# A two-layer transformer kernel: GpSimd adds the second self block's gated output, and two small changes of order

## The chip, the cores and the metric

The kernel runs on one core of a Trainium2 chip. The metric is the device time of one execution in microseconds (us), as a median over runs. The engines are TensorE (PE, matmul; PEld is its weight load), VectorE (DVE), ScalarE (ACT), GpSimd (POOL) and SyncE (SP, which issues most DMAs).

## What is computed

x has 16 sequences of 64 tokens and 128 features. Two layers follow one another, each with three blocks: self attention, cross attention to a context, and a feed-forward block. In layer 0 the normalised input of each block is scaled and shifted by a condition; queries and keys are rotated. In layer 1 only the self and the feed-forward block are modulated, and the outputs of these two are multiplied by a gate before they are added to x:

```python
shift_a, scale_a, gate_a, shift_m, scale_m, gate_m = jnp.split(c_proj, 6, axis=-1)
x_norm = modulate(_ln(x), shift_a, scale_a)
qkv = x_norm @ W_qkv + b_qkv
...
attn_out = attn_out @ W_proj + b_proj
x = x + gate_a[:, None] * attn_out
...
q_c = _ln(x) @ W_qc + b_qc
...
x = x + c_attn_out
x_norm2 = modulate(_ln(x), shift_m, scale_m)
h = jax.nn.gelu(x_norm2 @ W_mlp1 + b_mlp1)
h = h @ W_mlp2 + b_mlp2
x = x + gate_m[:, None] * h
```

Attention has 16 heads of 8 features. Everything is fp32.

## The kernel before

x stays on the chip as 8 tiles of 128 rows, each a pair of sequences. The work is a line of 48 items, g = 8 * block + pair, over the blocks SELF0, CROSS0, FFN0, SELF1 (g = 24 to 31), CROSS1 (32 to 39) and FFN1 (40 to 47). Every engine runs its own program over the same steps t (`for t in steps()`), written out by hand, and in step t each part works on an item at a fixed distance, so the blocks flow into one another without a barrier. Semaphores that count finished items tie the engines together. An engine does its instructions strictly in the order of its program, so a wait holds up all that stands behind it.

What the engines do in step t, in the order of their programs, as far as it matters here:

- **TensorE**: take_maxima(t-4) (L1019, subtracts the maxima that came by DMA into `flat`), turn_input(t) (L933, transposes z), block_output(t-6) (L900, into VY_ps), project(t-1) (L900, q, k, v into QK_ps), turn_output(t-5) (L1048), scores(t-2) (L1006), weigh_values(t-4) (L900 into O_ps; it waits for `o_ready`, the copy oT of the item before).
- **ScalarE**: exponentials(t-4) (L591, P), modulate(t) (L533; L522 for CROSS1), add_qk_bias(t-1) (L552, qkT), copy_output(t-5) (L600, oT; waits for turn_output(t-5)), place_v(t-1) (L567), gelu (L612). In two steps of a feed-forward block VectorE modulates, and for the last two items of each attention run it copies the output (L809).
- **VectorE**: column_maxima(t-3) (L769, mk), invert_sums and divide (L792, L801), join_maxima(t-3) (L779, mx), gate_output(t-6) (L836, gy, for SELF1 and FFN1, into one of two buffers), add_residual(t-6) (L845, x), normalise(t+1) (L716, z; waits for GpSimd's rstd), statistics(t+2) (L703 stats, L705 mv, L707 var; waits until x of the item eight before is added).
- **GpSimd**: spread_q(t-2) (L432, QM, two instructions), invert_deviation(t+1) (L438, rstd), add_bias(t-2) (L462, adds the output bias to x).
- **SyncE**: one DMA of the joined maxima per attention item (L394, `flat<-mx`), and the stores of x at the end.

add_residual ends with `x_ready` up by one; statistics, the output stores, and some of TensorE's products wait for a count of it. In steps 30 to 37 the added item is of SELF1 (g = 24 to 31), and statistics(t+2) is of the same pair. In step 26 statistics(28) is left out, and step 27 does it ahead of normalise(28), because the pair 28 needs it; statistics(29) then follows after normalise(28).

Of the kernel before, what the change touches and what calls it, by code (L numbers as in the profile page):

```python
# [23 lines left out]
ALU = mybir.AluOpType  # L24
# [6 lines left out]
PAIRS = B // 2  # L31
# [114 lines left out]
def build(nc, x_d, ctx_d, ctxT_d, condT_d, w_d, lnw_d, wmod_d, vec_d, row_d, const_d, few_d, out_d):  # L146
    with ExitStack() as stack:
# [130 lines left out]
        gated = sem("gated")  # L278
# [11 lines left out]
        def kind(g):  # L290
            return KINDS[g // PAIRS]
# [4 lines left out]
        def valid(g):  # L296
            return 0 <= g < N_ITEMS

        def attn(g):
            return valid(g) and kind(g) in ATTN  # L300
# [4 lines left out]
        def wait(eng, signal, count):  # L305

            if count > 0:
                eng.wait_ge(signal, count)
# [28 lines left out]
        def scaled(g):  # L337

            return 2 <= g < FFN0 * PAIRS

        def copied_by_vector(g):

            return attn(g) and (ffn(g + 1) or ffn(g + 2))

        def modulated_by_vector(g):

            return ffn(g) and g % PAIRS in (3, 4)
# [55 lines left out]
        @block.gpsimd  # L403
        def _(pool):

            nc.gpsimd.memset(VM[:], 0.0).then_inc(zeroed, 1)
            nc.gpsimd.memset(minus_half[:], -0.5).then_inc(zeroed, 1)
            pool.wait_ge(zeroed, 2)
            for h2 in range(2):
                for b in range(2):  # L410
                    at = 64 * h2
                    nc.gpsimd.memset(VM[at:at + 64, :, b, :, VC * h2 + HD:VC * h2 + VC], 1.0).then_inc(den_set, 1)
            pool.wait_ge(den_set, 4)

            hp_mask = const[:, C_HP:C_HP + 4].unsqueeze(2).broadcast_to([128, 4, S])

            def spread_q(g):

                a = attention_index(g)
                if a == 0:  # L420
                    pool.wait_ge(loaded["const"], 16)

                wait(pool, s_done, a - 2)
                if g == SELF1 * PAIRS + 2:
                    wait(pool, mx_ready, 2 * (a - 1))
                if kind(g) in ROPE:
                    wait(pool, qk_summed, rope_index(g) + 1)
                else:
                    wait(pool, q_copied, plain_index(g) + 1)
                for b in range(2):  # L430
                    q = qkT[:, a % 3, 0, b, :].unsqueeze(1).broadcast_to([128, 4, S])
                    nc.gpsimd.tensor_tensor(QM[:, a % 3, b], q, hp_mask, ALU.mult).then_inc(qm_ready, 1)  # L432

            def invert_deviation(g):

                wait(pool, z_ready, g - 1)
                wait(pool, var_done, g + 1)
                nc.gpsimd.tensor_tensor(rstd[:, g % 2:g % 2 + 1], var[:, g % 2:g % 2 + 1], minus_half[:],  # L438
                                        ALU.pow).then_inc(rstd_done, 1)
                if scaled(g):  # L440
                    pool.wait_ge(rstd_done, g + 1)
                    nc.gpsimd.tensor_scalar(shift[:, g % 2:g % 2 + 1], mv[:, g % 2, 0:1], rstd[:, g % 2:g % 2 + 1], -1.0,
                                            ALU.mult, ALU.mult).then_inc(shift_ready, 1)

            def invert_context_deviations():

                pool.wait_ge(ctx_var_done, 1)
                nc.gpsimd.tensor_tensor(ctx_rstd[:], ctx_var[:], minus_half[:].broadcast_to([128, PAIRS]), ALU.pow).then_inc(ctx_rstd_done, 1)

            def add_bias(g):  # L450

                p, n = g % PAIRS, biased_before(g)
                if n == 0:
                    pool.wait_ge(loaded["bias"], 16)
                wait(pool, z_ready, g + 1)
                if kind(g) in (SELF1, FFN1):
                    m = 0 if kind(g) == SELF1 else 1
                    pool.wait_ge(gate_loaded[m], 32)
                    bias = gate_rep[:, m, p, 1]
                else:  # L460
                    bias = bias_rep[:, BIASES[kind(g)]]
                nc.gpsimd.tensor_tensor(x[:, p], x[:, p], bias, ALU.add).then_inc(biased, 1)  # L462

            def set_context_ones():

                pool.wait_ge(rstd_done, 2)
                pool.wait_ge(ctx_zeroed, 1)
                for h2 in range(2):
                    for b in range(2):
                        at = 64 * h2  # L470
                        nc.gpsimd.memset(ctx_VM[at:at + 64, :, b, :, VC * h2 + HD:VC * h2 + VC], 1.0).then_inc(ctx_den_set, 1)
                pool.wait_ge(ctx_den_set, 4)

            for t in steps():
                if attn(t - 2):
                    spread_q(t - 2)
                if valid(t + 1):
                    invert_deviation(t + 1)
                if t == 0:
                    set_context_ones()  # L480
                if t == CONTEXT_STEP + 4:
                    invert_context_deviations()
                if valid(t - 2) and kind(t - 2) in BIASES:
                    add_bias(t - 2)

        @block.scalar
        def _(act):
# [128 lines left out]
            for t in steps():  # L616
                if attn(t - 4):
                    exponentials(t - 4)
                if valid(t) and not modulated_by_vector(t):
                    modulate(t)  # L620
                if attn(t - 1) and kind(t - 1) not in ROPE:
                    add_qk_bias(t - 1)
                if attn(t - 5) and not copied_by_vector(t - 5):
                    copy_output(t - 5)
                if attn(t - 1) and kind(t - 1) != CROSS0:
                    place_v(t - 1)
                if t == 0:
                    round_selectors()
                if valid(t + 1) and scaled(t + 1):
                    scale_and_shift(t + 1)  # L630
                if t in (1, 2):
                    place_context_values(t - 1)
                if ffn(t - 3) and (t - 3) % PAIRS == 0:
                    gelu(t - 3)
                if ffn(t - 2) and (t - 2) % PAIRS:
                    gelu(t - 2)

        @block.vector
        def _(dve):
# [210 lines left out]
            for t in steps():  # L850
# [14 lines left out]
                    rope_context(1)  # L865
                if t == 4:
                    set_modulation(1, 3)
                if valid(t - 6):
                    add_residual(t - 6, gy[:, gated_before(t - 6) % 2] if kind(t - 6) in (SELF1, FFN1) else output_of(t - 6))
                if t == CONTEXT_STEP + 5:  # L870
                    normalise_context(4, 8)
                if t == SELF1 * PAIRS + 3:
                    statistics(t + 1)
                if valid(t + 1) and not scaled(t + 1):
                    normalise(t + 1)
                if copied_by_vector(t - 5):
# [3 lines left out]
                if attn(t - 1) and kind(t - 1) in ROPE:  # L880
                    rope(t - 1)
                    rope_sum(t - 1)
                if valid(t + 2) and t != SELF1 * PAIRS + 2:
                    statistics(t + 2)
                if t == 1:
                    rope_context(0)
# [313 lines left out]
```

## Time and profile before

| | us |
|---|---|
| median of 3 runs | 184.85 (184.75 to 185.5) |
| the profiled execution | 184.79 |
| its span | 182.7 |

| engine | busy us | share of the span |
|---|---|---|
| TensorE matmul | 166.9 | 91% |
| TensorE weight load | 129.6 | 71% |
| VectorE | 150.7 | 82% |
| ScalarE | 127.5 | 70% |
| GpSimd | 84.9 | 46% |

No engine is full over the whole span; which one is late changes from stage to stage. The chain of work that ended last runs through TensorE, ScalarE, VectorE and the small DMAs of the maxima, with no line over 3% of the span. Busy shares are read by stage, and then the start times of the same instruction in successive steps: their distance is the length of the step.

### The profile page before, as it was taken

To read this page: it belongs to the slowest core of one execution; us is meant where nothing else is said; L and a number is where in the kernel's file an instruction comes from. 1 tells how busy PE (TensorE), PEld (TensorE's weight loads), DVE (VectorE), ACT (ScalarE), POOL (GpSimd) and SP (SyncE) were. 2 spreads that over 40 slices of the span, in tenths; PEclk is the share of its full clock that TensorE was granted. 3 is DMA by queue.
4 is the path that set the end of the run, shared out by engine and by line. 5 is a ranking of instruction groups with operands and counts; after the bars stand their busy time and mean duration, and the time that the engine had idled before them with its cause. 6 is when DMAs were issued, how large, how long until landed. Compare 5 with 4: busy or idle time off the path is not lost. (4 is left out here: it accounts for less than half of the span.)

```text
span 182.7 us, 8587 instructions
## 1 busy us (share of the span) xinstructions
PE 166.9 (91%) x3294; PEld 129.6 (71%) x3294; DVE 150.7 (82%) x495; ACT 127.5 (70%) x393; POOL 84.9 (46%) x173
## 2 busy tenths in 40 slices
PE   6879998999999999899999799999999899988994
PEld 2456776777777776588998676667776677677993
DVE  5469989999999999979987789889989989858623
ACT  2946987778466644567889688887887687659860
POOL 4344444444664455224476555466555466224400
PEclk9999999999999999999999999999999999999999
DMA  4997000000000000000299000000000000000011
GB/s 121 358 400 254 5 5 5 5 5 8 6 5 4 6 6 7 5 7 4 82 206 175 9 7 4 6 7 7 5 7 5 4 9 5 5 7 4 29 34 52
DMA packets 9855, 8.62 MB, mean 47 GB/s; under 512 B 2964, under 2 KB 8520, under 8 KB 9816
## 3 DMA queue, kind: packets, MB, share of 16 engines
q1 hardware_dynamic: 9296, 7.96, 15.7%
q8 instruction: 26, 0.43, 0.9%
q10 hardware_dynamic: 520, 0.13, 0.5%
q14 instruction: 13, 0.11, 0.2%
HBM read 7.27 MB, written 0.56 MB: 43 GB/s over the span
## 5 line engine op out<-in xcount | busy, mean ns | idle before, releaser
L432 POOL TENSOR_TENSOR QM<-qkT,const 128x256 f32<-128x256 f32 x64 | 38.3, 620 | 53.6 <-DVE qkT L761 27.1
L591 ACT ACTIVATE P<-ST_ps 128x512 f32<-128x512 f32 x64 | 34.7, 594 | 32.7 <-PE ST_ps L1019 32.6
L769 DVE TRANSPOSE_TENSOR_REDUCE mk<-ST_ps 128x32 f32<-128x1024 f32 x32 | 40.0, 1249 | 4.0 <-PE ST_ps L1006 3.2
L438 POOL TENSOR_TENSOR rstd<-var,minus_half 128x1 f32<-128x1 f32 x48 | 26.4, 551 | 30.1 <-DVE var L707 30.1
L900 PE MATMUL QK_ps<-xnT,w 128*128 128x128 f32 x224 | 32.0, 277 | 0.5 <-ACT hT L612 0.4
L900 PEld LDWEIGHTS QK_ps<-xnT,w 128*128 128x128 f32 x224 | 28.2, 192 | 1.2 <-issue 1.0
L1006 PE MATMUL ST_ps<-QM,qkT 32*64 32x256 f32 x384 | 27.7, 387 | 0.5 <-ACT P L591 0.4
L1019 PE MATMUL ST_ps<-flat,negsel 128*128 128x512 f32 x64 | 23.4, 446 | 4.9 <-DMA flat<-mx 4.4
L533 ACT ACTIVATE xnT<-T_ps,mod_shift,mod_scale 128x64 f32<-128x64 f32 x72 | 25.5, 414 | 0.3 <-PE T_ps L933 0.2
L900 PEld LDWEIGHTS O_ps<-VM,P 128*32 128x32 f32 x1536 | 15.6, 110 | 10.3 <-issue 10.0
L900 PE MATMUL O_ps<-VM,P 128*32 128x18 f32 x1536 | 17.7, 187 | 1.4 <-ACT oT L600 1.4
L1006 PEld LDWEIGHTS ST_ps<-QM,qkT 32*64 32x64 f32 x384 | 13.5, 131 | 7.6 <-issue 3.0
L716 DVE TENSOR_SCALAR z<-x,mv,rstd 128x128 f32<-128x128 f32 x34 | 13.0, 381 | 2.3 <-POOL rstd L438 2.1
L567 ACT ACTIVATE VM<-QK_ps 64x64 f32<-64x64 f32 x64 | 14.3, 223 | 0.6
L1019 PEld LDWEIGHTS ST_ps<-flat,negsel 128*128 128x128 f32 x64 | 9.5, 188 | 7.2 <-DMA flat<-mx 6.6
L703 DVE BATCH_NORM_STATS2 stats<-x 128x6 f32<-128x128 f32 x48 | 13.7, 285 | 1.1 <-DMA x<-in_x 1.1
L933 PE MATMUL T_ps<-const,z 128*128 128x128 f32 x48 | 13.5, 282 | 0.6 <-ACT xnT L533 0.6
L779 DVE TENSOR_TENSOR mx<-mk 32x32 fp32r<-32x32 f32 x64 | 11.8, 184 | 2.0
L900 PE MATMUL VY_ps<-w,oT 128*128 128x128 f32 x64 | 12.3, 275 | 0.0
L612 ACT ACTIVATE hT<-QK_ps,vec 128x128 f32<-128x128 f32 x32 | 9.2, 369 | 2.9 <-PE QK_ps L900 2.9
L900 PEld LDWEIGHTS VY_ps<-w,oT 128*128 128x128 f32 x64 | 9.7, 191 | 1.8
L1048 PE MATMUL O_ps<-const,o 128*128 128x128 f32 x32 | 9.4, 294 | 1.7 <-DVE o L801 1.6
(92 smaller groups left out, 293.7 us busy)
## 6 DMA issues: line engine op xcount, KB each, us to landing
gate_rep<-gate_rows SPq DMA_DIRECT2D x4, 512.0 KB, 9.6
w<-in_w SPq DMA_DIRECT2D x2, 512.0 KB, 7.8
ctxT<-in_ctxT SPq DMA_DIRECT2D x1, 512.0 KB, 6.5
w<-in_w SPq DMA_DIRECT2D x2, 256.0 KB, 7.3
ctx<-in_ctx SPq DMA_DIRECT2D x1, 512.0 KB, 9.9
flat<-mx SPq DMA_DIRECT2D x32, 8.0 KB
out_x<-x SPq DMA_DIRECT2D x8, 64.0 KB, 1.5
w<-in_w SPq DMA_DIRECT2D x1, 448.0 KB, 5.8
```

The source lines that it names most:

```text
L432: nc.gpsimd.tensor_tensor(QM[:, a % 3, b], q, hp_mask, ALU.mult).then_inc(qm_ready, 1)
L438: nc.gpsimd.tensor_tensor(rstd[:, g % 2:g % 2 + 1], var[:, g % 2:g % 2 + 1], minus_half[:], ALU.pow).then_inc(rstd_done, 1)
L533: i = nc.scalar.activation(xnT[:, g % 3, 0, b], T_ps[:, S * b:S * b + S], ACT.Identity, scale=mod_scale[:, k, 2 * p + b:2 * p + b + 1], bi ...
L567: i = nc.scalar.activation(VM[at:at + 64, m % 4, b, :, VC * h2:VC * h2 + HD], value_tile(g)[64 * b:64 * b + 64, 64 * h2:64 * h2 + 64].rear ...
L591: nc.scalar.activation(P[:, a % 2, bank].rearrange("p b h s -> p (b h s)"), ST_ps[:, at:at + 512], ACT.Exp, scale=SCALE).then_inc(p_ready, 1)
L703: nc.vector.bn_stats(stats[:, g % 2], x[:, p]).then_inc(stats_done, 1)
L716: nc.vector.tensor_scalar(z[:, g % 2], x[:, g % PAIRS], mv[:, g % 2, 0:1], rstd[:, g % 2:g % 2 + 1], ALU.subtract, ALU.mult).then_inc(z_re ...
L769: nc.vector.tensor_reduce(mk[:, a % 2], ST_ps[:, 1024 * (a % 2):1024 * (a % 2) + 1024].rearrange("p (j q) -> p q j", q=32), AX.X, ALU.max, ...
L900: return nc.tensor.matmul(out, lhsT, rhs, start=first, stop=last)
L933: mm = nc.tensor.transpose(T_ps[:, 0:128], z[:, g % 2], ident)
L1006: i = nc.tensor.matmul(ST_ps[64 * h2:64 * h2 + 64, at:at + 256], keys[rows, b], QM[rows, a % 3, b].rearrange("p h s -> p (h s)"), start=b ...
L1019: i = nc.tensor.matmul(ST_ps[:, at:at + 512], negsel[:, b], flat[:, a % 2], start=False, stop=True, skip_group_check=True)
```

## The change

Three edits. First, the add of the gated output to x for the eight SELF1 items goes from VectorE (add_residual) to GpSimd (add_gated), in the same step, behind rstd and ahead of add_bias; it waits for gy, for the bias of the item, and for the adds before it. Second, for the items 24, 25, 26 and 35, 36, 37 ScalarE's copy_output(t-5) goes ahead of modulate(t) and add_qk_bias(t-1); these are the attention items of layer 1 whose step modulates no CROSS1 item and that VectorE doesn't copy. Third, in step 27 statistics(29) moves from behind normalise(28) to ahead of it, right behind statistics(28).

```diff
+        def copied_first(g):
+
+            return attn(g) and g >= SELF1 * PAIRS and not (valid(g + 5) and kind(g + 5) == CROSS1) and not copied_by_vector(g)
...
+            def add_gated(g):
+
+                n = gated_before(g)
+                wait(pool, gated, n + 1)
+                wait(pool, biased, biased_before(g) + 1)
+                wait(pool, x_ready, g)
+                nc.gpsimd.tensor_tensor(x[:, g % PAIRS], x[:, g % PAIRS], gy[:, n % 2], ALU.add).then_inc(x_ready, 1)
...
                 if t == CONTEXT_STEP + 4:
                     invert_context_deviations()
+                if valid(t - 6) and kind(t - 6) == SELF1:
+                    add_gated(t - 6)
                 if valid(t - 2) and kind(t - 2) in BIASES:
                     add_bias(t - 2)
...
                 if attn(t - 4):
                     exponentials(t - 4)
+                if copied_first(t - 5):
+                    copy_output(t - 5)
                 if valid(t) and not modulated_by_vector(t):
                     modulate(t)
                 if attn(t - 1) and kind(t - 1) not in ROPE:
                     add_qk_bias(t - 1)
-                if attn(t - 5) and not copied_by_vector(t - 5):
+                if attn(t - 5) and not copied_by_vector(t - 5) and not copied_first(t - 5):
                     copy_output(t - 5)
...
-                if valid(t - 6):
+                if valid(t - 6) and kind(t - 6) != SELF1:
                     add_residual(t - 6, gy[:, gated_before(t - 6) % 2] if kind(t - 6) in (SELF1, FFN1) else output_of(t - 6))
...
                 if t == SELF1 * PAIRS + 3:
                     statistics(t + 1)
+                    statistics(t + 2)
...
-                if valid(t + 2) and t != SELF1 * PAIRS + 2:
+                if valid(t + 2) and t not in (SELF1 * PAIRS + 2, SELF1 * PAIRS + 3):
                     statistics(t + 2)
```

## Rows read from the trace of the kernel before

**Rows 1.** Busy time by stretch; us, then PE, PEld, DVE, ACT, POOL (instructions), clock.

```profile
131.00:144.00 13.00, 11.92 (x299) 8.91 (x288) 11.79 (x34) 8.82 (x30) 7.21 (x14) 1.00 0.03 7
```

**Rows 2.** Timeline of VectorE, step 31: start, length, line, tiles.

```profile
115.35 1.25 DVE L769 TRANSPOSE_TENSOR_REDUCE mk<-ST_ps 128x32 f32<-128x1024 f32 x1 [0.18 <-PE ST_ps L1006]
...
117.53 0.29 DVE L836 TENSOR_TENSOR gy<-VY_ps,gate_rep 128x128 f32<-128x128 f32 x1
117.91 0.29 DVE L845 TENSOR_TENSOR x<-x,gy 128x128 f32<-128x128 f32 x1
118.12 0.34 DVE L716 TENSOR_SCALAR z<-x,mv,rstd 128x128 f32<-128x128 f32 x1
118.38 0.28 DVE L703 BATCH_NORM_STATS2 stats<-x 128x6 f32<-128x128 f32 x1
```

**Rows 3.** Timeline of VectorE, from the mk of step 30 to that of step 38.

```profile
111.42 1.25 DVE L769 TRANSPOSE_TENSOR_REDUCE mk<-ST_ps 128x32 f32<-128x1024 f32 x1
...
129.57 0.34 DVE L716 TENSOR_SCALAR z<-x,mv,rstd 128x128 f32<-128x128 f32 x1
...
137.40 0.51 DVE L845 TENSOR_TENSOR x<-x,gy 128x128 f32<-128x128 f32 x1
137.83 0.63 DVE L716 TENSOR_SCALAR z<-x,mv,rstd 128x128 f32<-128x128 f32 x1
138.38 0.28 DVE L703 BATCH_NORM_STATS2 stats<-x 128x6 f32<-128x128 f32 x1
...
138.91 0.15 DVE L707 TENSOR_SCALAR var<-mv 128x1 f32<-128x1 f32 x1
138.99 1.25 DVE L769 TRANSPOSE_TENSOR_REDUCE mk<-ST_ps 128x32 f32<-128x1024 f32 x1
...
143.19 1.25 DVE L769 TRANSPOSE_TENSOR_REDUCE mk<-ST_ps 128x32 f32<-128x1024 f32 x1
```

**Rows 4.** Timeline of GpSimd, in the same stretch.

```profile
118.94 1.19 POOL L432 TENSOR_TENSOR QM<-qkT,const 128x256 f32<-128x256 f32 x2 [1.73 <-ACT qkT L552]
...
129.66 1.29 POOL L432 TENSOR_TENSOR QM<-qkT,const 128x256 f32<-128x256 f32 x2 [1.42 <-ACT qkT L552]
...
137.14 1.23 POOL L432 TENSOR_TENSOR QM<-qkT,const 128x256 f32<-128x256 f32 x2 [1.11 <-ACT qkT L552]
139.21 0.55 POOL L438 TENSOR_TENSOR rstd<-var,minus_half 128x1 f32<-128x1 f32 x1 [0.83 <-DVE var L707]
139.73 0.46 POOL L462 TENSOR_TENSOR x<-x,bias_rep 128x128 f32<-128x128 f32 x1
```

**Rows 5.** Timeline of TensorE, steps 31 to 33 and step 40.

```profile
116.27 0.72 PE L1019 MATMUL ST_ps<-flat,negsel 128*128 128x512 f32 x2
...
117.83 0.27 PE L1048 MATMUL O_ps<-const,o 128*128 128x128 f32 x1
...
119.46 0.73 PE L900 MATMUL O_ps<-VM,P 128*32 128x18 f32 x64 [0.33 <-ACT oT L600]
120.12 0.73 PE L1019 MATMUL ST_ps<-flat,negsel 128*128 128x512 f32 x2
...
123.69 0.73 PE L1019 MATMUL ST_ps<-flat,negsel 128*128 128x512 f32 x2
...
154.09 0.73 PE L900 MATMUL O_ps<-VM,P 128*32 128x18 f32 x64 [0.33 <-ACT oT L600]
```

**Rows 6.** Timeline of all engines, steps 27 to 29.

```profile
102.86 0.55 POOL L438 TENSOR_TENSOR rstd<-var,minus_half 128x1 f32<-128x1 f32 x1 [1.86 <-DVE var L707]
...
103.52 0.39 DVE L716 TENSOR_SCALAR z<-x,mv,rstd 128x128 f32<-128x128 f32 x1 [0.80 <-POOL rstd L438]
...
108.01 1.25 DVE L769 TRANSPOSE_TENSOR_REDUCE mk<-ST_ps 128x32 f32<-128x1024 f32 x1 [0.66 <-PE ST_ps L1006]
```

**Rows 7.** The chain that ended last: start, length, what (the DMAs of steps 38, 42).

```profile
145.37 1.91 DMA flat<-mx
...
159.78 2.34 DMA flat<-mx
```

## The prediction

> **What bounds the kernel now.** I took the busy times of the stages first, then the timeline of one VectorE step in the second self block, then the same steps later on, then the chain. In the stretch 131 to 144 us VectorE is busy 11.79 of 13.00 us while ScalarE has 8.82 and GpSimd 7.21 [rows 1]: here the vector queue is the limit. TensorE's granted clock is 1.00 in that stretch and, on the page, nines in every slice, so it is at its upper level (2.4 GHz) and plays no part.
>
> Call a step t what the loop calls it; VectorE's step begins with its column maximum (mk). Steps 30 to 37 are those that gate and add a SELF1 pair. [rows 2] show step 31: mk at 115.35, gy at 117.53 (2.18 later), x at 117.91, z at 118.12, stats at 118.38 (0.85 after gy). The shortest way from stats to the next mk is 138.99 less 138.38, 0.61 [rows 3]. So VectorE's own work in a gated step is 2.18 + 0.85 + 0.61 = 3.64 us. From mk of step 30 (111.42) to mk of step 38 (143.19) there are eight steps in 31.77 us, 3.97 each [rows 3]. The early ones wait for TensorE, the last three take about 4.2 (138.99 to 143.19) with no wait: there x takes 0.51 and z 0.63 in place of 0.29 and 0.34 [rows 2, 3], because QM on GpSimd starts at 137.14 just ahead of x at 137.40 and runs until 138.37 [rows 3, 4]. So there are three bounds in this stretch: VectorE's queue, its meetings with QM, and TensorE's loop.
>
> TensorE's loop in a step that modulates a SELF1 pair: take_maxima at 116.27, turn_output at 117.83, weigh_values at 119.46 after an idle time of 0.33 that ScalarE's oT ended, the next take_maxima at 120.12: 3.85 us. One step later, where ScalarE modulates a CROSS1 pair with one short instruction, it is 3.57 (123.69 less 120.12) [rows 5].
>
> **The change part by part.**
>
> *The add moves to GpSimd.* VectorE loses x: z can start 0.21 after gy, the spacing that it has behind x, and not 0.59 after it (118.12 less 117.53), so 0.38 of the queue is freed [rows 2]. But statistics(t + 2) works on the same pair of x that add_residual(t - 6) has just written ((t + 2) mod 8 = (t - 6) mod 8), so it now waits for GpSimd in the same step. The round trip from gy's start: gy 0.29 [rows 2]; VectorE to GpSimd 0.15 (var ends at 138.91 + 0.15 = 139.06, rstd starts at 139.21) [rows 3, 4]; the add 0.46, taken from the 128x128 add of the bias on the same engine [rows 4]; GpSimd to VectorE 0.11 (rstd ends at 102.86 + 0.55 = 103.41, z starts at 103.52) [rows 6]. Sum 1.01, against 0.85 now. The step's own length becomes 2.18 + 1.01 + 0.61 = 3.80 us: 0.16 longer than its 3.64, but 0.40 shorter than the last three steps are. z, which fills part of the wait, costs nothing.
>
> Does QM still meet x or z? x is gone. z starts about 0.21 after gy. GpSimd's queue in step t is QM of t - 2, rstd, the new add, the bias, then QM of the next step. After the add (until gy + 0.90) come the bias and then QM, at gy + 1.35 at the earliest, over in 1.19 [rows 4], rstd 0.5 after that: all done at gy + 3.1, ahead of the next gy at 3.80. So the add also keeps QM behind z, and the meetings that cost 0.5 us a step go. Queued behind the waiting add are the bias (its next use is six steps on), QM (scores use it more than 1.5 us later) and rstd, wanted by z at gy + 4.0: 0.9 in hand.
>
> Bounds of the round trip, since no row shows this add: from below 0.29 + 0.15 + 0.41 + 0.11 = 0.96 if only the spacing of GpSimd's work counts (x at 139.73 started 0.52 after rstd at 139.21 although that took 0.55, so recorded ends overlap) [rows 4]; from above the add starts only when z ends. Against the latter: z at 129.57 (0.34) had begun 0.09 before QM at 129.66, and the pair of QM took 1.29 where the undisturbed one at 118.94 takes 1.19 [rows 3, 4]: 0.10 lost; had z kept it out until z's recorded end at 129.91, it would have lost 0.25. The new add comes 0.23 behind z, so I take 1.01.
>
> Sum of this part: eight steps of 3.80 are 30.4, so mk of step 38 comes at 111.42 + 30.4 = 141.8, 1.37 sooner. Not all of it arrives. In step 39 take_maxima starts after the flat DMA at 145.37 + 1.91, 147.3 now [rows 7]. The one a step before follows the end of mx of step 37 (just ahead of gy, so mk + 2.15) by 2.0 to 2.4 us, the two DMA times of the chain [rows 7]: 138.0 + 2.15 + 2.4 = 142.55, and TensorE's 3.57 then gives 146.1. **Gain 1.2 us.** The pace also needs the two-step loop mk, DMA, take_maxima, scores, mk to fit: 2.15 + 2.4 + 3.0 (take_maxima to the end of scores, 119.46 less 0.33 less 116.27 [rows 5], and the context's transpose) = 7.55 of 7.60. It just does.
>
> *The output copy ahead of the modulation* (g = 24, 25, 26 in steps 29 to 31, and 35 to 37 in steps 40 to 42). ScalarE's oT can go as soon as turn_output is done, 1.56 + 0.27 = 1.83 after take_maxima, so it ends near + 2.3 and weigh_values follows scores directly at + 2.86 in place of + 3.19: up to 0.35 off a step that TensorE and ScalarE bound [rows 5]. In steps 30 and 31 VectorE bounds after the first part, so this hides; 0.1 at most remains. In step 41 and 42 weigh_values follows scores or the hidden product at once already. In step 40 (weigh_values at 154.09 with the same 0.33 before it) [rows 5] it is on the chain, but flat of mx must have come as well: mx of step 40 ends 1.2 sooner, and 2.0 to 2.4 for its DMA leaves 0 to 0.3. I take 0.2. The cost: modulation, qkT and the value copies start up to 0.5 later in six steps, since ScalarE now waits for turn_output. QM in steps 31 and 32 moves by as much; rstd then ends 0.6 ahead of the moment when gated comes. Covered; uncovered it would stall the add, and through it the statistics, by what is over.
>
> *Two statistics at step 27.* statistics(29) moves into the wait of z for rstd, 0.80 us at 103.52 [rows 6]; its 0.61 of work goes ahead of z. mk of step 28 starts 0.6 sooner, and step 29's mk at 108.01 has waited 0.66 for scores [rows 6], which hang on ScalarE's exponentials and not on VectorE. All of it is taken by that wait: 0, with nothing below (the same three instructions) and 0.1 above as bounds. No DMA issue moves, and SP's queue stays as it is.
>
> **Sum.** The profiled execution took 184.79 with a span of 182.70, so 2.09 lies around the span; the median of three is 184.85, 0.06 over it. 184.79 - 1.2 - 0.2 = 183.4. What follows step 43 (the last feed-forward block, TensorE back to back) shifts as a whole. VectorE stays the bound in steps 30 to 37, now through the trip to GpSimd.
>
> **Rivals.**
> A, *the trip costs more and eats the gain.* z keeps GpSimd out until its recorded end at gy + 0.55; then 0.46 and 0.11: stats at + 1.12, a step of 3.91, 0.9 us less gained over eight steps: 184.3. For it speaks that DVE's x and z double beside QM; against it the 0.10 of QM at 129.66. The rule of the Trainium skill, SBUF — State Buffer, "Who interferes with whom", is this one: a port pair shared by VectorE and GpSimd is locked for a whole instruction, and the later one blocks fully. The 0.63 of z agrees with it; the 1.29 of QM shows a lock that ends sooner than z's record does.
> B, *slower: the trip turns into the bound outright.* The add is released anew 0.15 after z's end and is stretched as the pair of QM is at 129.66, by 0.10, and a little more: + 0.55 + 0.15 + 0.59 + 0.11 = 1.40, a step of 4.19, 33.5 for eight against 31.8, less the 0.2 of the copy: 186.3. It decides from a trip of 1.32 (a step of 4.11) on. Against it: VectorE to GpSimd runs at 0.15 wherever the trace shows it.
> C, *more gain.* The trip is 0.96 and the flat DMAs take 2.0: steps of 3.75 and all of step 40's 0.3 arrive: 182.8.
> D, *the copy does what it says but delays QM past the add* in steps 30 to 32: three stalls of about 0.25, 184.1. For it: all GpSimd work is in one queue, and QM stands ahead of the add; against it the 0.6 in hand.
>
> **How the numbers follow.** 0.5% (0.92 us) is about what a measurement of this kernel can tell from no change. Forecast 0.50, C 0.12, A 0.18, D 0.10, B 0.10. Faster by over 0.5% means below 183.93: the forecast except its upper edge of 0.02, and C: 0.60. Within: A, D and the edge: 0.30. Slower: B, 0.10. The range from 182.6 to 184.9 leaves out B and the tail of C.
>
> **What would show it.** gy to stats 1.01 in steps 30 to 37 with an idle time ended by GpSimd; mk to mk 3.80 throughout, none of 4.2; x gone from VectorE and z 0.34 beside no QM; QM no sooner than 1.3 after gy; weigh_values in steps 29 to 31 and 40 no longer ended by oT; mk of step 38 near 141.8; the wait of 0.80 at z of step 27 filled and mk of step 29 where it was. I am wrong if gy to stats exceeds 1.15, or if take_maxima waits for flat in every step from 32 on.

## The result and the profile after

The changed kernel took 182.3 us (median of 4, 182.23 to 183.37), the kernel before 184.8 (184.48 to 185.5): a ratio of 0.9884 with a 95% interval of 0.9849 to 0.9918. The medians differ by 2.5 us; by the ratio, which is taken beside runs of the kernel before, it is faster by 2.1, 1.5 to 2.8 with its interval. The forecast of 183.4 is a ratio of 0.992, just outside that interval. The median of 182.3 lies 0.3 below the low end of the range (182.6); by the ratio the time is 182.7 (0.9884 of 184.85), just inside it. The direction and the mechanism of the forecast hold; one price in it, the trip to GpSimd, and a small transfer were mis-sized, and a stall that it took for a meeting went too.

The page of the kernel after, first the busy times, then three of the costliest groups (busy and mean ns of one, then the idle time just before them and what ended most of it):

```profile
PE 166.7 (92%) x3294; PEld 129.7 (72%) x3294; DVE 147.7 (82%) x487; ACT 127.8 (71%) x393; POOL 87.7 (49%) x181
...
L917 PE MATMUL O_ps<-VM,P 128*32 128x18 f32 x1536 | 17.8, 187 | 0.0
L719 DVE BATCH_NORM_STATS2 stats<-x 128x6 f32<-128x128 f32 x48 | 13.7, 286 | 3.6 <-POOL x L474 2.8
...
L732 DVE TENSOR_SCALAR z<-x,mv,rstd 128x128 f32<-128x128 f32 x34 | 12.1, 354 | 1.7 <-POOL rstd L442 1.4
```

Eight instructions left VectorE (495 to 487) and came to GpSimd (173 to 181). The statistics now wait 2.8 us for GpSimd's x: 8 times 0.34. The products O_ps<-VM,P no longer wait for oT (1.4 us in this row of the page before), and z has a mean of 354 ns in place of 381, since it meets QM less often.

The stretch that answers to [rows 1]: busy us (instructions) of PE, PEld, DVE, ACT, POOL, then the clock.

```profile
129.50:141.50 12.00, 11.93 (x341) 8.82 (x336) 10.07 (x34) 9.72 (x35) 8.57 (x18) 1.00 0.04 8
```

VectorE is busy 10.07 of 12.00 us and no longer full; TensorE is, 11.93 of 12.00, though the ends of its matmuls are modelled. Now the timeline of VectorE of the kernel after, which answers to [rows 2] and [rows 3], from step 27 to step 38:

```profile
103.37 0.40 DVE L732 TENSOR_SCALAR z<-x,mv,rstd 128x128 f32<-128x128 f32 x1 [0.17 <-POOL rstd L442]
103.69 1.24 DVE L785 TRANSPOSE_TENSOR_REDUCE mk<-ST_ps 128x32 f32<-128x1024 f32 x1
107.82 1.25 DVE L785 TRANSPOSE_TENSOR_REDUCE mk<-ST_ps 128x32 f32<-128x1024 f32 x1 [1.23 <-PE ST_ps L1023]
...
111.24 1.25 DVE L785 TRANSPOSE_TENSOR_REDUCE mk<-ST_ps 128x32 f32<-128x1024 f32 x1
...
113.77 0.29 DVE L852 TENSOR_TENSOR gy<-VY_ps,gate_rep 128x128 f32<-128x128 f32 x1 [0.39 <-PE VY_ps L917]
...
115.60 1.25 DVE L785 TRANSPOSE_TENSOR_REDUCE mk<-ST_ps 128x32 f32<-128x1024 f32 x1 [0.24 <-PE ST_ps L1023]
...
117.78 0.29 DVE L852 TENSOR_TENSOR gy<-VY_ps,gate_rep 128x128 f32<-128x128 f32 x1
117.99 0.34 DVE L732 TENSOR_SCALAR z<-x,mv,rstd 128x128 f32<-128x128 f32 x1
118.67 0.29 DVE L719 BATCH_NORM_STATS2 stats<-x 128x6 f32<-128x128 f32 x1 [0.34 <-POOL x L474]
...
119.29 1.25 DVE L785 TRANSPOSE_TENSOR_REDUCE mk<-ST_ps 128x32 f32<-128x1024 f32 x1
...
141.44 1.25 DVE L785 TRANSPOSE_TENSOR_REDUCE mk<-ST_ps 128x32 f32<-128x1024 f32 x1
```

The timeline of GpSimd of the kernel after, step 31 and the QM of step 32:

```profile
118.15 0.49 POOL L474 TENSOR_TENSOR x<-x,gy 128x128 f32<-128x128 f32 x1 [0.55 <-DVE gy L852]
...
119.37 1.18 POOL L436 TENSOR_TENSOR QM<-qkT,const 128x256 f32<-128x256 f32 x2 [0.33 <-ACT qkT L566]
```

gy starts at 117.78, the add at 118.15, stats at 118.67: the round trip from gy to stats is 0.89 us, and it is 0.89 in all eight steps. The last seven steps are all alike: 141.44 less 115.60 is 25.84, 3.69 each. The step before them is 4.36 (115.60 less 111.24): gy waited 0.39 for TensorE and mk another 0.24. TensorE had itself waited for the maxima of step 29, which came 2.68 after mx's end. The timeline of TensorE of the kernel after, step 30:

```profile
112.67 0.73 PE L1036 MATMUL ST_ps<-flat,negsel 128*128 128x512 f32 x2 [0.81 <-DMA flat<-mx]
```

**Where the time came from**, in the two profiled executions, 184.79 and 182.23, which differ by 2.56 us. Counted from mk of step 27 (100.11 before, 99.96 after):

| to | before | after | gain |
|---|---|---|---|
| mk of step 38 | 43.08 | 41.47 | 1.61 |
| mk of step 42 | 57.49 | 55.84 | 1.65 |
| take_maxima of step 43 | 62.05 | 59.95 | 2.10 |
| end of the last x | 80.62 | 78.51 | 2.11 |

The other 0.45 lies elsewhere: 0.15 ahead of mk of step 27, and 0.30 behind the last x (4.06 against 3.76). The change touches neither; executions of the kernel before lay between 183.8 and 185.7 with one exception (186.9), so such differences of single executions are not read further.

The kernel before lost 2.65 us in steps 30 to 37 against eight undisturbed steps of 3.64. 1.37 of it are the meetings with QM: z in step 35, x and z in steps 36 and 37. Another 0.35 is a stall of VectorE in step 35, which is no meeting. VectorE's timeline of the kernel before shows that x stood still there ahead of its start and then took its undisturbed 0.29:

```profile
133.46 0.29 DVE L845 TENSOR_TENSOR x<-x,gy 128x128 f32<-128x128 f32 x1 [0.44 <-issue]
133.67 0.64 DVE L716 TENSOR_SCALAR z<-x,mv,rstd 128x128 f32<-128x128 f32 x1
```

Of the rest, 0.82 is in steps 30 to 32, which TensorE bounds, and 0.11 in step 34.

### The profile page after: what moved, and what is told of

Same layout as the page of the kernel before. It is cut to its first block, busy times and chain, and to the rows that moved or that the text cites. A ratio compares the mean times of both kernels' runs of the same rounds, so it can differ in the third digit from the quotient of the medians.

```text
span 180.4 us, 8587 instructions
## 1 busy us (share of the span) xinstructions
PE 166.7 (92%) x3294; PEld 129.7 (72%) x3294; DVE 147.7 (82%) x487; ACT 127.8 (71%) x393; POOL 87.7 (49%) x181
## 4 chain that ended last, share of the span: by engine, by line
PE 34%; DVE 24%; issue 21%; DMA 9%; ACT 4%; POOL 3%; SPq 2%; DVEq 1%; POOLq 0%; ACTq 0%
PE QK_ps L917 7%; PE O_ps L917 6%; DMA flat<-mx 6%; PE ST_ps L1023 6%; PE VY_ps L917 5%; PE ST_ps L917 4%; PE ST_ps L1036 4%; DVE mk L785 4%; DMA ctxT<-in_ctxT 3%; DVE mx L795 3%; DVE turned L766 3%; DVE stats L719 3%; DVE rden L808 2%; DVE mv L721 2%; DVE x L861 2%
## 5 line engine op out<-in xcount | busy, mean ns | idle before, releaser
L732 DVE TENSOR_SCALAR z<-x,mv,rstd 128x128 f32<-128x128 f32 x34 | 12.1, 354 | 1.7 <-POOL rstd L442 1.4
```

## Experiments

Each kernel was timed beside the kernel before, and the ratio is to that. "mk 38" and "end" are lengths of the table above, from mk of step 27 to mk of step 38 and to the end of the last x, from one trace each. Where VectorE adds and QM is left free (before, stats_only, copy_late_only, meet_qm), mk 38 lies between 42.57 and 43.08, according to how x and z happen to meet QM; differences of that size between two such traces are not read.

| kernel | what it is | median us | ratio (95%) | mk 38 | end |
|---|---|---|---|---|---|
| before | | 184.8 | | 43.08 | 80.62 |
| after | all three edits | 182.3 | 0.9884 (0.9849 to 0.9918) | 41.47 | 78.51 |
| add_only | the first alone | 183.05 | 0.9903 (0.9873 to 0.9932) | 41.70 | 79.03 |
| copy_only | the second alone | 186.16 | 1.0063 (1.0039 to 1.0087) | 44.63 | 82.06 |
| stats_only | the third alone | 184.64 | 0.9982 (0.9955 to 1.0010) | 42.63 | 79.97 |
| no_copy | first and third | 183.17 | 0.9908 (0.9875 to 0.9942) | 41.50 | 78.98 |
| hold_qm | VectorE adds, QM held | 183.27 | 0.9926 (0.9898 to 0.9953) | 41.69 | 79.13 |
| hold_qm_copy | the same, second and third | 183.23 | 0.9915 (0.9886 to 0.9943) | 41.54 | 79.36 |
| late_copies | after, copies 35 to 37 only | 182.71 | 0.9886 (0.9852 to 0.9920) | 41.44 | 78.66 |
| copy_late_only | before, copies 35 to 37 | 184.80 | 0.9996 (0.9971 to 1.0021) | 42.57 | 80.28 |
| z_after | after, z behind statistics | 184.62 | 0.9994 (0.9969 to 1.0018) | 43.28 | 80.33 |
| trip_twice | after, trip made longer | 185.93 | 1.0069 (1.0045 to 1.0092) | 44.85 | 81.88 |
| meet_qm | before, QM moved onto x | 184.78 | 1.0005 (0.9981 to 1.0029) | 42.89 | 80.32 |
| bias_first | after, bias ahead of add | 182.81 | 0.9890 (0.9859 to 0.9921) | 41.68 | 78.54 |

### Each edit alone

**add_only**: add_gated on GpSimd and its call, and the eight adds taken from VectorE; nothing else.

```diff
+                if valid(t - 6) and kind(t - 6) == SELF1:
+                    add_gated(t - 6)
...
-                if valid(t - 6):
+                if valid(t - 6) and kind(t - 6) != SELF1:
                     add_residual(t - 6, ...)
```

> The kernel before with the first edit alone (GpSimd adds the SELF1 outputs). Theory T (the gain is VectorE's collisions with QM removed; the step is then the trip to GpSimd): gy to stats 0.89, steps of 3.69 from step 31 to 38, mk of step 38 about 1.4 us sooner than before, 1.2 to 1.6 us off the time. Rival C (the output copies carry half of the gain): 0.8 us or less here. Rival E (nothing before step 38 matters, TensorE's loop decides): under 0.5 us.

The first edit alone brings most of it: 0.9903, 1.8 us by the ratio and so more than the 1.2 to 1.6 that were expected, and 1.38 us at mk 38. The trip is 0.89. Steps 33 and 35 to 37 are 3.69. Step 34 is 3.99: TensorE's scores took 1.61 there, with gaps in their weight loads put down to "issue", in place of 1.09, and mk waited 0.22 for them. Steps 30 to 32, which TensorE bounds, stay at 3.94, 3.84 and 3.96 as in the kernel before.

**copy_only**: the copy of items 24 to 26 and 35 to 37 goes ahead of the modulation, in the kernel before.

```diff
+                if copied_first(t - 5):
+                    copy_output(t - 5)
                 if valid(t) and not modulated_by_vector(t):
                     modulate(t)
```

> The kernel before with the second edit alone (output copy ahead of the modulation for six items). Theory T: steps 29 to 31 shorten on TensorE, but VectorE's 3.64 and its collisions with QM take that back; step 40 and 41 gain 0.35 to 0.7: together 0.3 to 0.8 us. Rival C: 1.2 us or more.

A miss: it is slower, by 0.6%. VectorE's timeline of this kernel shows where, in steps 31 to 33:

```profile
117.42 0.72 DVE L785 TENSOR_TENSOR mx<-mk 32x32 fp32r<-32x32 f32 x2
...
122.23 0.29 DVE L851 TENSOR_TENSOR x<-x,gy 128x128 f32<-128x128 f32 x1
122.44 0.73 DVE L722 TENSOR_SCALAR z<-x,mv,rstd 128x128 f32<-128x128 f32 x1
...
125.89 0.29 DVE L842 TENSOR_TENSOR gy<-VY_ps,gate_rep 128x128 f32<-128x128 f32 x1
126.27 0.70 DVE L851 TENSOR_TENSOR x<-x,gy 128x128 f32<-128x128 f32 x1
126.89 0.63 DVE L722 TENSOR_SCALAR z<-x,mv,rstd 128x128 f32<-128x128 f32 x1
127.44 0.28 DVE L709 BATCH_NORM_STATS2 stats<-x 128x6 f32<-128x128 f32 x1
```

and the timeline of its GpSimd:

```profile
115.97 1.19 POOL L436 TENSOR_TENSOR QM<-qkT,const 128x256 f32<-128x256 f32 x2 [2.24 <-ACT qkT L556]
...
117.63 0.45 POOL L466 TENSOR_TENSOR x<-x,gate_rep 128x128 f32<-128x128 f32 x1
...
122.48 1.19 POOL L436 TENSOR_TENSOR QM<-qkT,const 128x256 f32<-128x256 f32 x2 [0.92 <-ACT qkT L556]
...
126.20 1.23 POOL L436 TENSOR_TENSOR QM<-qkT,const 128x256 f32<-128x256 f32 x2 [1.31 <-ACT qkT L556]
```

QM hangs on ScalarE's qkT, which now comes behind the copy. In GpSimd's step 31 it starts at 115.97, counted from mk of step 27 0.9 later than in the kernel before. It meets nothing there, but rstd and the bias behind it come late too, and the bias falls onto mx (the joined maxima, two instructions), which takes 0.72 in place of 0.40. Before that TensorE had waited 0.64 for the maxima of step 29, which made step 30 longer by 0.28. By gy of step 32 VectorE is 0.50 behind the kernel before (21.77 for 21.27 from mk of step 27), while QM of that step comes when it did (22.40 in both). So from step 32 on it is VectorE's lateness that puts QM onto z, and then onto x and z. In step 33 x takes 0.70 and z 0.63, stats comes 1.55 after gy (0.85 undisturbed, [rows 2]), and the step is 4.34. The next steps keep that phase: 4.02, 4.30, 4.32, 4.03. In the kernel before the same meetings were in only some of the steps [rows 3]. Of the 1.55 that this kernel is behind at mk 38, 0.58 are there at mk of step 33 and 0.97 come in steps 33 to 37.

**stats_only**: statistics(t + 2) of step 27 ahead of normalise.

```diff
                     statistics(t + 1)
+                    statistics(t + 2)
...
-                if valid(t + 2) and t != SELF1 * PAIRS + 2:
+                if valid(t + 2) and t not in (SELF1 * PAIRS + 2, SELF1 * PAIRS + 3):
```

> The kernel before with the third edit alone (two statistics in step 27). All theories: mk of step 28 0.6 us sooner, mk of step 29 where it was, 0.0 us (within 0.1).

mk of step 28 comes 0.61 sooner (3.73 for 4.34 from mk of step 27) and mk of step 29 does not (7.87 for 7.90). The interval of the ratio contains 1.

**no_copy**: the first and the third edit, by the two diffs of add_only and stats_only.

> The changed kernel without its second edit, so the add on GpSimd and the two statistics. Theory T: as the add alone, 1.2 to 1.6 us off the kernel before, and 0.6 to 1.0 us slower than the whole change. If the copies only work once VectorE has been relieved, this is short of the whole change by more than the copies alone gain on the kernel before.

As add_only, and by the ratios 0.4 us slower than the whole change where 0.6 to 1.0 had been expected. Against the kernel after it is 0.47 later at the end of the last x. 0.30 of that arises in step 38, where no copy is moved (3.97 for 3.67): TensorE's scores stood still there, as its timeline of no_copy shows,

```profile
144.69 0.66 PE L1017 MATMUL ST_ps<-QM,qkT 32*64 32x256 f32 x8 [0.28 <-issue]
```

and they do so in late_copies too (0.29), but not in the kernel after. The cause is open. The timeline of TensorE of no_copy, at step 40:

```profile
149.57 0.74 PE L1030 MATMUL ST_ps<-flat,negsel 128*128 128x512 f32 x2
...
152.77 0.73 PE L911 MATMUL O_ps<-VM,P 128*32 128x18 f32 x64 [0.32 <-ACT oT L610]
153.43 0.73 PE L1030 MATMUL ST_ps<-flat,negsel 128*128 128x512 f32 x2
```

and that of the kernel after:

```profile
149.28 0.74 PE L1036 MATMUL ST_ps<-flat,negsel 128*128 128x512 f32 x2
...
152.09 0.74 PE L917 MATMUL O_ps<-VM,P 128*32 128x18 f32 x64
152.78 0.73 PE L1036 MATMUL ST_ps<-flat,negsel 128*128 128x512 f32 x2
```

The wait of 0.32 for oT is gone and TensorE's step is 3.50 in place of 3.86, as the copy was meant to do. Part of it is lost again in the next step, where the kernel after waits 0.30 for flat; 0.2 is left at mk of step 42.

### Is it the offload, or the meeting with QM?

**hold_qm**: VectorE still adds, as before; GpSimd's QM alone is held until z is done, in the eight steps.

```diff
                 if g == SELF1 * PAIRS + 2:
                     wait(pool, mx_ready, 2 * (a - 1))
+                if SELF1 * PAIRS + 5 <= g < SELF1 * PAIRS + 13:
+                    wait(pool, z_ready, g + 3)
```

> The kernel before (VectorE adds), with one wait more: in GpSimd's steps 31 to 38 QM is held until z of the vector step before is done. Nothing else moves. Theory T (the collision of QM with x and z costs the step 0.5 us, not the place of the add): x 0.29, z 0.34 in all steps, VectorE's step 3.64, mk of step 38 1.4 to 1.9 us sooner than before, the time 1.2 to 1.8 us below before. Rival Q (relieving VectorE's queue of the add is what counts): no gain, within 0.3 us. Rival S: QM comes late for the scores and the time rises.

One line of waiting gives what the offload gives: 0.9926 beside 0.9903 of add_only, with 41.69 beside 41.70 at mk 38. VectorE's timeline, step 35:

```profile
132.55 0.29 DVE L838 TENSOR_TENSOR gy<-VY_ps,gate_rep 128x128 f32<-128x128 f32 x1
133.28 0.29 DVE L847 TENSOR_TENSOR x<-x,gy 128x128 f32<-128x128 f32 x1 [0.44 <-issue]
133.49 0.34 DVE L718 TENSOR_SCALAR z<-x,mv,rstd 128x128 f32<-128x128 f32 x1
```

x is 0.29 and z 0.34 in every gated step, gy to stats is 0.85 (1.20 in step 35), and a step that VectorE bounds is 3.64, the value that the prediction had worked out from undisturbed rows. So VectorE was not late because it had one add too many but because it stood still beside QM. The offload even costs 0.05 a step against this. The two come out equal at mk 38 because hold_qm has one stall of 0.35 in step 35 (below), which only kernels with VectorE's add have; add_only has the long scores of step 34.

**hold_qm_copy**: the same, with the diffs of copy_only and stats_only.

> The held QM together with the second and third edit, the add staying on VectorE. Theory T: as fast as the whole change or up to 0.4 us faster (steps of 3.64 against 3.69 on VectorE, TensorE's 3.57 below both): 182.0 to 182.5 us. Rival Q: about the copies alone, 184.2 to 184.6 us.

The copies that cost 0.6% alone cost nothing once QM is held: 0.9915. The 182.0 to 182.5 that was expected missed by 0.7. It is 1.54 ahead of the kernel before at mk 38, though in steps 30 and 32 mx met GpSimd's bias (0.56 and 0.57 in place of 0.40), and only 1.26 at the end, since the flat of step 42 took 2.75 us from mx's end to take_maxima, against 1.97 in the kernel after.

**meet_qm**: the opposite: in the kernel before, QM waits for gy, so that it falls onto x and z in all eight steps.

```diff
+                if SELF1 * PAIRS + 5 <= g < SELF1 * PAIRS + 13:
+                    wait(pool, gated, g - SELF1 * PAIRS - 4)
```

> The kernel before, VectorE adding, with QM on GpSimd released by gy of the vector step before, in GpSimd's steps 31 to 38, so that it starts beside x in every gated step. Theory T (x waits out the first QM instruction and z the second): x ends 0.75 and z 1.3 us after QM starts, gy to stats 1.5 or more, the step 4.2 to 4.4 in all eight, 2 to 4 us slower than before. If VectorE's x gets in first in each step, x stays 0.29 and only z is long: the step near 4.2. Rival (the long x and z have another cause, such as the place in the program): only the steps that are long before are long.

Mostly inconclusive, 1.0005: in six of eight steps the wait for ScalarE's qkT came last and QM started 0.7 to 1.47 after gy. In step 35 the stall put x onto QM all the same: x ended 0.77 and z 1.32 after QM's start, as was expected of a meeting. In the last two it was as meant, as VectorE's timeline shows

```profile
138.10 0.29 DVE L847 TENSOR_TENSOR x<-x,gy 128x128 f32<-128x128 f32 x1
138.31 0.64 DVE L718 TENSOR_SCALAR z<-x,mv,rstd 128x128 f32<-128x128 f32 x1
```

beside GpSimd's

```profile
138.15 1.29 POOL L434 TENSOR_TENSOR QM<-qkT,const 128x256 f32<-128x256 f32 x2 [1.41 <-DVE gy L838]
```

x got in 0.05 ahead of QM and kept its 0.29; z met QM and took 0.64. That meeting alone costs 0.30, and the step was 3.93.

### Which copies help, which harm?

**late_copies**: the kernel after, with the copies of 35, 36 and 37 only.

```diff
-            return attn(g) and g >= SELF1 * PAIRS and ...
+            return g > SELF1 * PAIRS + 8 and attn(g) and g >= SELF1 * PAIRS and ...
```

> The changed kernel with the output copy moved ahead only for the items 35 to 37 (steps 40 to 42), not in steps 29 to 31. Theory T: the early three hide behind VectorE's steps of 3.69, so this is the whole change within 0.2 us. Rival: the early ones carry 0.3 us or more.

0.9886, the same as the kernel after. The early three bring nothing by then: mk of step 33 is at 23.03 in the kernel after and in no_copy, and at 22.97 here.

**copy_late_only**: the same three in the kernel before, by the diff of copy_only with that condition.

> The kernel before with the output copy ahead of the modulation only for the items 35 to 37 (steps 40 to 42). The six copies alone made the kernel 1.1 us slower. Theory T (the three early copies do it: they hold QM back by 0.5 us at ScalarE, so that QM meets x and z from step 32 on): the late ones alone are harmless, 0.2 to 0.6 us faster than before. Rival: the late copies cost time themselves, slower than before by 0.5 us or more.

0.9996 and 42.57 at mk 38: neither the gain of 0.2 to 0.6 that was expected nor a loss. So it is the early three that cost copy_only its 0.6%, in the way shown there; QM has no part in steps 40 to 42. TensorE's step from take_maxima of step 40 to that of 41 shortens from 3.86 to 3.58 as wanted, but the flat of step 42 then took 2.67, and the gain didn't reach the end.

### What the trip costs

**z_after**: the kernel after, with statistics(t + 2) ahead of normalise(t + 1) in the eight steps, so that nothing of VectorE overlaps the new add.

```diff
+                if SELF1 * PAIRS + 6 <= t < SELF1 * PAIRS + 14:
+                    statistics(t + 2)
                 if valid(t + 1) and not scaled(t + 1):
                     normalise(t + 1)
```

> The changed kernel with the statistics ahead of z in steps 30 to 37, so that z no longer fills the wait for GpSimd and no longer starts ahead of the add. Theory T (z costs the add nothing, the trip is 0.89): gy to stats 0.85 to 0.89, the step 0.2 to 0.3 longer (3.9 to 4.0), 1.4 to 2.2 us slower than the whole change. Rival L (z holds the add up by a shared port): the add starts or ends 0.1 us or more sooner after gy than in the changed kernel.

VectorE's timeline of this kernel, step 33,

```profile
125.69 0.29 DVE L852 TENSOR_TENSOR gy<-VY_ps,gate_rep 128x128 f32<-128x128 f32 x1
126.54 0.29 DVE L719 BATCH_NORM_STATS2 stats<-x 128x6 f32<-128x128 f32 x1 [0.56 <-POOL x L474]
...
127.17 0.41 DVE L732 TENSOR_SCALAR z<-x,mv,rstd 128x128 f32<-128x128 f32 x1
```

and GpSimd's:

```profile
126.06 0.45 POOL L474 TENSOR_TENSOR x<-x,gy 128x128 f32<-128x128 f32 x1 [1.46 <-DVE gy L852]
```

The add starts 0.37 after gy, as with z ahead of it, and takes 0.45 in place of 0.49; stats comes at + 0.85 or + 0.86 in place of + 0.89. So z, which runs beside the add, costs it 0.03 and no more. The step is 3.98, 0.29 longer, since z no longer fills the wait; some 0.07 of it is that z now meets QM and takes 0.41. With that the whole gain is gone (0.9994): the new wait is affordable only because z stands in it.

**trip_twice**: the kernel after, with one more add of the same size on GpSimd, into a spare tile that nobody reads, and a wait for it ahead of add_gated's. It is work added, to make the trip longer.

```diff
+                nc.gpsimd.tensor_tensor(spare[:], gy[:, n % 2], gy[:, n % 2], ALU.add).then_inc(spared, 1)
+                pool.wait_ge(spared, n + 1)
                 nc.gpsimd.tensor_tensor(x[:, g % PAIRS], x[:, g % PAIRS], gy[:, n % 2], ALU.add).then_inc(x_ready, 1)
```

> The changed kernel with one more add of gy on GpSimd, into a spare tile, between the arrival of gy and the add to x, and a wait on it, in each of the eight gated steps: the trip is lengthened by one GpSimd add and its semaphore. Theory T (the trip to GpSimd bounds the gated step): gy to stats 0.89 + 0.5 to 0.6, the step 4.2 to 4.3, 3.5 to 4.5 us slower than the changed kernel, and slower than the kernel before. Rival (another wait is as late as the trip): less than 2 us.

VectorE's timeline, step 33: gy at 127.00, stats at 128.37, a trip of 1.37, and mk to mk 4.17:

```profile
124.82 1.25 DVE L789 TRANSPOSE_TENSOR_REDUCE mk<-ST_ps 128x32 f32<-128x1024 f32 x1
...
127.00 0.29 DVE L856 TENSOR_TENSOR gy<-VY_ps,gate_rep 128x128 f32<-128x128 f32 x1
...
128.37 0.29 DVE L723 BATCH_NORM_STATS2 stats<-x 128x6 f32<-128x128 f32 x1 [0.82 <-POOL x L478]
...
128.99 1.25 DVE L789 TRANSPOSE_TENSOR_REDUCE mk<-ST_ps 128x32 f32<-128x1024 f32 x1
```

It is 3.6 us slower than the kernel after by the medians, 3.4 by the traces to the end of the last x, and slower than the kernel before (1.0069). The step is 2.80 plus the trip in all: 0.89 gives 3.69, 1.37 gives 4.17, so all of the trip is on the path. Rival B's arithmetic holds with it (a trip of 1.40, a step of 4.19, 186.3). What B gave as the reason for so long a trip, z keeping the add out, is not what makes it long here.

**bias_first**: the kernel after, with add_bias ahead of add_gated in GpSimd's program.

```diff
-                if valid(t - 6) and kind(t - 6) == SELF1:
-                    add_gated(t - 6)
                 if valid(t - 2) and kind(t - 2) in BIASES:
                     add_bias(t - 2)
+                if valid(t - 6) and kind(t - 6) == SELF1:
+                    add_gated(t - 6)
```

> The changed kernel with GpSimd's bias ahead of the gated add: the bias fills the wait for gy, and QM may start 0.4 us sooner after gy (0.8 in place of 1.23), still behind z. Theory T (the trip bounds, QM and rstd have slack): same trip, same steps of 3.69, the time within 0.3 us of the changed kernel. Rival (QM or rstd hold something up): 0.5 us or more faster.

Trip 0.89 and steps 3.69 again from step 32 on, and 0.9890: there the bias fits into the idle time ahead of gy. In steps 30 and 31 it falls onto mx instead (0.57 and 0.71 in place of 0.40, step 31 is 4.00); in the kernel after the add ahead of it keeps it away from there. QM then starts 0.82 after gy (126.67 with gy at 125.85) in place of 1.23 and still behind z's end at about + 0.55. So it takes the add alone, not add and bias, to keep QM behind z:

```profile
126.22 0.48 POOL L474 TENSOR_TENSOR x<-x,gy 128x128 f32<-128x128 f32 x1 [1.13 <-DVE gy L852]
126.67 1.18 POOL L436 TENSOR_TENSOR QM<-qkT,const 128x256 f32<-128x256 f32 x2
```

(the timeline of its GpSimd). None of these kernels is clearly ahead of the kernel after.

## Why the prediction was right or wrong

- **VectorE, its meetings with QM and TensorE's loop bound steps 30 to 37: right, with one step misread.** hold_qm takes only the meetings away and gains 0.7%, with a step of 3.64 as worked out. But the prediction said of the last three steps that they have no wait. Step 35 has one, 0.35 late and put down to "issue", and its x is undisturbed. That this stall goes with VectorE's add was not foreseen.
- **The add on GpSimd keeps QM behind z: right.** QM comes 1.23 after gy or later (1.35 was forecast as the earliest, 1.3 as the sign), x is gone from VectorE, and z is 0.34 in all eight steps.
- **The trip: mis-sized.** Forecast 1.01, with 0.96 as its lower bound; measured 0.89. The add itself was right within 0.03 (0.49 for 0.46). The two hand-overs were not: 0.08 from gy's end to the add in place of 0.15, and 0.03 from the add's end to stats in place of 0.11. I had taken both from one-column instructions (var, rstd) in [rows 3], [rows 4] and [rows 6], as no row had these two pairs of instructions; the lower bound varied only the add and so was no bound. Both hand-overs should have been left open downwards.
- **The pace of 3.80 in eight steps: two misses that cancel, by luck.** Seven steps are 0.11 shorter, 0.77 in all. The first is 4.36, 0.56 more, because TensorE bounds it. Together 0.2, so mk of step 38 gains 1.61 for 1.37. In add_only, where the copies do not shift the first steps, TensorE bounds three of them, and the gain is 1.38.
- **How much arrives at take_maxima of step 39: a little low.** 1.2 was forecast, 1.53 measured (47.21 less 45.68), since take_maxima of step 38 came 2.16 after mx's end where 2.4 had been allowed for, after a wait of 0.26 for flat, and mk of step 37 was 0.1 further ahead. The 3.58 from there to take_maxima of step 39 is the 3.57 of the forecast. In steps 32 to 37 take_maxima comes 1.95 to 1.98 after mx's end.
- **The output copies: right in kind, and in size as far as it can be told.** weigh_values of layer 1 waits for oT nowhere any more (in steps 29 to 31 and 40 it did). The forecast of 0.2 compares with 0.47 between the traces of no_copy and the kernel after, of which 0.30 comes with the stall of step 38; the intervals of their times overlap, so the size is not settled. The cost I had set against QM's 0.6 in hand is real: alone the early copies make the kernel 0.6% slower. The way is another one than a stalled add: the bias onto mx, and VectorE's lateness, which brings it onto QM. The first edit covers both (the bias and QM behind the add), and the prediction did not say what the copies cost without it.
- **The third edit at nothing: right**, by stats_only and by add_only beside no_copy (183.05 and 183.17). The wait of 0.80 ahead of z [rows 6] is 0.17, mk of step 28 is 0.6 sooner, and mk of step 29 then waits 1.23 for scores in place of 0.66.
- **What follows step 43 shifts as a whole: right, but the transfer just ahead of it did not.** From mk of step 42 to take_maxima of step 43 0.45 was gained that no step of the prediction had: the flat of step 42 comes 1.97 after mx in place of 2.42. The prediction knew both values, 1.91 and 2.34 [rows 7], and took the longer one as given.

Of the difference between the forecast gain of 1.39 and the measured 2.56 in the profiled executions, 0.45 is this transfer, 0.26 the pace and the copies (1.65 for 1.39 at mk of step 42), 0.01 the rest of the kernel, and 0.45 lies where the change does nothing.

**The rivals.** A fell: with z beside it the add starts at + 0.37 and not at + 0.55, and z_after puts the price of z at 0.03. A rests on the rule of the Trainium skill, SBUF — State Buffer, "Who interferes with whom". The runs agree with it that the one that issues later stands still: x ends 0.77 and z 1.32 after the start of QM's two instructions in copy_only (126.97 and 127.52 against 126.20), one of them for each. They show the hold as shorter than z's recorded 0.34, though: an add that starts 0.16 after z loses 0.03. B did not happen: trip_twice shows that a trip of its length would cost what it says, but this kernel's trip is 0.43 short of its point of decision. C, a shorter trip and shorter transfers, is what happened, with 0.89 and not 0.96; the median is 0.5 below C's 182.8, the time by the ratio 0.1. D fell: QM stood nowhere in the add's way in the kernel after (the add starts 0.37 after gy in all eight steps), and the early copies cost nothing on balance there (mk of step 33 is where it is without them).

## What to carry to other kernels

Before an operation is moved to another engine because its queue is full, ask whether the queue is full of work or of standing still beside the other engine: instructions whose recorded length varies between two values (0.29 and 0.51 or 0.70, 0.34 and 0.63) tell it, and a wait of one line that moves the other engine's instruction may bring the same. What makes a new round trip affordable is the work that stands in it (z here, worth some 0.2 to 0.3 us a step); put the waiting instruction behind everything that doesn't need it. A change of order that is harmless in one schedule can shift a third engine's work onto another's in the next: test such edits both alone and together.

## What the runs showed of the hardware

**The hand-over between VectorE and GpSimd is not one number.** From recorded end to recorded start it was 0.08 us from gy to GpSimd's add and 0.03 from that add to stats, against 0.15 from var to rstd and 0.11 from rstd to z, which are one-column instructions. But it was 0.14 from z to QM (hold_qm) and from gy to QM (meet_qm), with full tiles too, so the size of the tile alone doesn't decide. What does is open.

**Who comes first decides, within some hundredths.** x with a lead of 0.05 over QM kept its 0.29 (meet_qm), while z with 0.04 lost (0.73, copy_only, step 32). z with a lead of 0.16 cost the add 0.03. mx, a pair of instructions, can be met as well: it took 0.56 to 0.72 where GpSimd's bias or QM began 0.04 to 0.21 after it (copy_only, hold_qm_copy, bias_first, stats_only, copy_late_only), and 0.39 to 0.45 everywhere else in steps 28 to 38, beside rstd alone or a bias that had begun before it too.

**A small transfer is late when an instruction packet goes just ahead of it.** The maxima go by one DMA of 8 KB in 68 packets. The DMA view of the kernel before, from mx's end in step 42 to take_maxima of step 43 (159.7 to 162.2; 40 slices of 0.0625 us; then the packets, MB and share by queue):

```profile
GB/s 0 0 0 0 0 0 0 0 0 0 0 0 0 0 0 0 131 0 0 0 29 41 29 0 0 14 14 4 0 0 0 0 0 0 0 262 0 0 0 0
...
q1 hardware_dynamic: 68, 0.01, 2.1%
q14 instruction: 1, 0.01, 0.8%
```

and the same of the kernel after (157.9 to 159.95):

```profile
GB/s 0 0 0 0 0 0 0 0 0 0 0 0 0 0 0 0 0 0 0 0 0 0 0 0 12 47 52 40 8 0 0 0 0 0 0 0 0 320 0 0
...
q1 hardware_dynamic: 68, 0.01, 2.6%
```

Before, a packet of q14 (131 GB/s in one slice) comes just ahead, and the 68 packets split into two bunches, the second at 161.3 to 161.5. After, there is no such packet here and one bunch. In all seven traces with the add on GpSimd take_maxima of step 43 follows mx by 1.93 to 1.97, in the seven in which VectorE adds by 2.19 to 2.75. In step 29 it is the other way: 2.53 to 2.68 in the six kernels with the early copies, 2.23 at most in the others. The packet of q14 is there each time: it starts 0.78 to 1.10 after mx's end in those seven at step 42, in none of the others, and 1.14 to 1.48 after it in those six at step 29, where in the others it starts at 0.54 or earlier. Of the 224 transfers of steps 27 to 42 in the 14 traces, all 23 with a q14 packet that starts 1.0 to 1.5 after mx's end have their last packet end at 1.60 to 2.00; of the other 201, 191 have it at 1.42 to 1.53. The profile calls the kind of this queue "instruction", so where its packet falls plausibly depends on the length of the programs and on their pace; no run isolates it, and it stays a correlation. It is worth 0.25 to 0.8 us each time.

**A stall of 0.35 us at one place of VectorE's program.** In every kernel in which VectorE adds, its x of step 35 starts some 0.35 late with an idle time of 0.44 to 0.46 put down to "issue" (hold_qm above, where GpSimd was idle at that moment). TensorE has such stalls in its scores (0.28 in no_copy, step 38). Their cause stays open.
